# Edge counts by pairs of blocks: one addition over 20 destinations, and half of the source one-hots on ScalarE

**Trace summary.** How to read it: one execution, slowest core, us unless ns; L and a number is a source line. 1 busy time by engine, 2 the same in 40 slices (tenths; PEclk the granted TensorE clock), 3 DMA queues, 4 the chain that set the end, 5 groups by cost and what they waited for, 6 DMA issues and landing times.

```text
span 2563.7 us, 31459 instructions
## 1 busy us (share of the span) xinstructions
PE 2227.0 (87%) x10936; PEld 1622.6 (63%) x10983; DVE 1173.8 (46%) x3135; ACT 459.5 (18%) x652; POOL 947.0 (37%) x1219
## 2 busy tenths in 40 slices
PE   4135777768999999999999999969999999996997
PEld 4102333334644554677777777759999999996776
DVE  6975666664000000133433333346767676762122
ACT  0010110101211100023323233321211111111221
POOL 1299988994101300000000000056666666660200
PEclk9998999999999999999999999979999999997999
DMA  4001111112331232300000001133333333321000
GB/s 104 0 1 52 52 52 52 39 39 72 103 103 39 72 110 62 106 1 1 11 11 1 11 1 40 38 95 104 96 90 97 93 97 92 98 65 34 11 20 20
DMA packets 110245, 139.87 MB, mean 55 GB/s; under 512 B 16113, under 2 KB 95930, under 8 KB 109962
## 3 DMA queue, kind: packets, MB, share of 16 engines
q1 hardware_dynamic: 86842, 79.72, 9.9%
q0 software_dynamic: 19968, 57.96, 8.3%
q10 hardware_dynamic: 3280, 0.21, 0.1%
HBM read 110.69 MB, written 27.16 MB: 54 GB/s over the span
## 4 chain that ended last, share of the span: by engine, by line
PE 80%; DVE 8%; issue 4%; POOL 4%; ACT 2%; DMA 1%; DVEq 1%; SPq 0%; PEld 0%; POOLq 0%; PEldq 0%; ACTq 0%
PE ps L642 23%; PE ps L835 14%; PE ps L852 10%; PE ps L770 7%; PE ps L787 7%; PE ps L810 6%; PE ps L951 3%; PE ps L937 3%; PE ps L662 3%; DVE hbs L1328 2%; PE ps L624 2%; DVE slot L1328 2%; POOL hau L489 2%; POOL hbs L495 1%; PE ps L748 1%
## 5 line engine op out<-in xcount | busy, mean ns | idle before, releaser
L549 POOL DMA_INDIRECT hau<-node_table,idx_src x416 | 395.9, 952 | 991.7 <-issue 870.0
L835 PE MATMUL ps<-hbs,hau 128*128 128x256 f32 x1600 | 407.7, 381 | 0.0
L852 PE MATMUL ps<-hau 128*128 128x192 f32 x1664 | 339.6, 331 | 22.3 <-issue 15.7
L489 POOL TENSOR_SCALAR hau<-iota_w,hau 128x128 bf16<-128x128 f32 x472 | 311.9, 676 | 76.4 <-PE ps L624 44.0
L852 PEld LDWEIGHTS ps<-hau 128*128 128x128 f32 x1664 | 293.8, 192 | 45.9 <-issue 17.0
L835 PEld LDWEIGHTS ps<-hbs,hau 128*128 128x128 f32 x1600 | 295.6, 191 | 22.7
L1514 DVE TENSOR_TENSOR hau<-ps,hau 128x384 f32 x416 | 231.2, 556 | 168.8 <-PE ps L852 156.7
L624 PE MATMUL ps<-hau 128*128 128x300 bf16 x472 | 136.2, 323 | 166.9 <-DVE slot L1328 63.7
L642 PE MATMUL ps<-slot,hau 128*128 128x512 bf16 (+2 forms) x1180 | 238.2, 354 | 3.7 <-DVE slot L1328 2.5
L1469 DVE SCALAR_TENSOR_TENSOR hbs<-ps,rout,hbs 128x256 f32<-128x256 f32 x200 | 88.9, 480 | 324.1 <-PE ps L770 324.1
L624 PEld LDWEIGHTS ps<-hau 128*128 128x128 bf16 x472 | 44.8, 98 | 267.6 <-DVE slot L1328 105.5
(11 more groups left out here) (252 smaller groups left out, 2529.4 us busy)
## 6 DMA issues: line engine op xcount, KB each, us to landing
slot<-counts SPq DMA_DIRECT2D x4, 3200.0 KB, 12.3
hbs<-counts SPq DMA_DIRECT2D x3, 3200.0 KB, 13.1
hau<-node_table,idx_src POOLq DMA_INDIRECT x416, 2.8
counts<-slot SPq DMA_DIRECT2D x2, 3200.0 KB, 11.1
counts<-hbs SPq DMA_DIRECT2D x2, 3200.0 KB, 11.3
hbs<-in_x SPq DMA_DIRECT2D x2, 3072.0 KB
counts<-slot SPq DMA_DIRECT2D x2, 2400.0 KB, 9.6
hbs<-counts SPq DMA_DIRECT2D x2, 2400.0 KB, 10.7
```

What stands on the lines that cost most here:

```text
L489: ins = g.tensor_scalar(src1h[:, m % 2, j, :], iota_w[:, :], srctab[:, t + j:t + j + 1], None, ALU.is_equal)
L549: g.indirect_dma_start(out=ring[:, q % SLOTS, t % 4, :], out_offset=None, in_=node_table[:, :], in_offset=bass.IndirectOffsetOnAxis(ap=idx ...
L835: mm = pe.matmul(ps[:, 4 + tile % 2, 0:D], sums[:, h * RELS + r, p0:p0 + P], rw[h][:, r, :], start=(i == 0), stop=(i == HALVES * RELS - 1))
L852: mm = pe.matmul(ps[:, t % 4, h * MW:(h + 1) * MW], ring[:, q % SLOTS, t % 4, h * P:(h + 1) * P], spots[:, t % MBUF, :], start=True, stop= ...
```

**Old kernel.**

| | before |
|---|---|
| median of 3 runs | 2564.28 us (2562.83 to 2565.35) |
| the profiled execution: time, span | 2565.37 us, 2563.7 us |
| busy in the span: PE, DVE, POOL, ACT | 87%, 46%, 37%, 18% |
| POOL, source one-hots (L489) | 472 of 676 ns |
| PE, products of one-hots (L624) | 472, idle before them 166.9 us |
| DVE, additions to the counts (L1328) | 472 of 300 columns, first at 134.5 us, last at 608.0 us |
| PE, dense products (L642, both buffers) | 2067 records, 353 to 354 ns |

**Task.**

```python
deg = jax.ops.segment_sum(jnp.ones_like(dst, dtype=jnp.float32), dst, num_segments=n_nodes)
deg_inv_sqrt = jnp.where(deg > 0, jax.lax.rsqrt(jnp.maximum(deg, 1.0)), 0.0)
norm = deg_inv_sqrt[src] * deg_inv_sqrt[dst]
...
h = x @ W
msg = h[src] * norm[:, None]
out = jax.ops.segment_sum(msg, dst, num_segments=n_nodes)
return out + b
```

**Change tried.** Two blocks of edges now share one area of 25 x 20 counts. The even block's product writes all 500 columns and the odd block's is accumulated into 300 of them, at an offset between 0 and 8 that PE reads from a table (`pair_tab`). DVE adds the area once per pair. The key one-hots are made per pair, in four buffers instead of two, and with gaps of 8 columns that POOL clears once. The one-hot of the odd block's source is made by ACT, as Relu(1 - |w - source|) in two steps; POOL makes that of the even block. PE multiplies the first pair of a quad after the third of a tile's six dense products, the second behind the sixth. Left out of this diff are places where the new window width and semaphore counts take over the old ones.

```diff
@@ -57,7 +57,10 @@
 KEYS = TILES * WIN
-AW = 4 * P + 2 * WIN
+QW = 20
+AW = 4 * P + 2 * QW
+KBUF = 4
 PARTS = 3
...
@@ -179,9 +182,10 @@
     made = union[:, 3072:7168]
-    src1h = made[:, 0:512].bitcast(BF16).rearrange("p (s j w) -> p s j w", s=2, j=4)
-    key1h = made[:, 512:1712].bitcast(BF16).rearrange("p (s a w b) -> p s a w b", s=2, a=2, b=2)
-    iota_key = made[:, 2912:3212].bitcast(FP16).rearrange("p (w b) -> p w b", b=2)
+    src1h = made[:, 0:512].bitcast(BF16).rearrange("p (s j w) -> p s j w", s=KBUF, j=2)
+    key1h = made[:, 512:2512].bitcast(BF16).rearrange("p (s t w b) -> p s t w b", s=KBUF, t=TILES, b=2)
+    off_src = made[:, 2512:2768].rearrange("p (s w) -> p s w", s=2)
+    iota_key = made[:, 2912:3212].bitcast(FP16).rearrange("p (t w b) -> p t w b", t=TILES, b=2)
     keytab = made[:, 3212:3420].bitcast(FP16)
...
@@ -464,9 +472,10 @@
         ins.then_inc(limits_set, 1)
-        g.iota(iota_key[:, :, :], [[1, KEYS], [0, 2]], base=0, channel_multiplier=0,
+        g.iota(iota_key.rearrange("p t w b -> p (t w) b"), [[1, KEYS], [0, 2]], base=0, channel_multiplier=0,
                allow_small_or_imprecise_dtypes=True).then_inc(tables_made, 1)
         g.tensor_copy(ident_bf[:, :], ident[:, :]).then_inc(tables_made, 1)
+        g.memset(made[:, 512:2512], 0.0).then_inc(tables_made, 1)
...
@@ -482,13 +491,14 @@
-        def source_columns(m, t):
-            if m >= 2:
-                g.wait_ge(quad_mm, 4 * (m - 1))
-            for j in range(4):
-                ins = g.tensor_scalar(src1h[:, m % 2, j, :], iota_w[:, :], srctab[:, t + j:t + j + 1], None,
-                                      ALU.is_equal)
-            ins.then_inc(src_1h, 1)
+        def source_columns(c, k):
+            for p in range(2):
+                m, t = 2 * (Q0[c] + k) + p, 4 * (QLO[c] + k) + 2 * p
+                if m >= KBUF:
+                    g.wait_ge(pair_mm, m - KBUF + 1)
+                g.tensor_scalar(src1h[:, m % KBUF, 0, :], iota_w[:, :], srctab[:, t:t + 1], None,
+                                ALU.is_equal).then_inc(src_1h, 1)
...
@@ -613,35 +622,48 @@
-        def quad(c, k):
-            m = Q0[c] + k
+        second = [None]
+        def pair(c, k, p):
+            m = 2 * (Q0[c] + k) + p
+            if p == 0:
+                i = 2 * (QLO[c] + k)
+                _, second[0] = nc.values_load_multi_w_load_instructions(
+                    pair_tab[0:1, i:i + 2], engines=(mybir.EngineType.PE,), min_val=0, max_val=QW - WIN,
+                    skip_runtime_bounds_check_because="clamped to the window when the table is made")
             pe.wait_ge(src_1h, m + 1)
+            pe.wait_ge(src_act, m + 1)
             pe.wait_ge(key_1h, m + 1)
-            for j in range(4):
-                i = 4 * m + j
-                if i >= 2:
-                    pe.wait_ge(added, i - 1)
-                pe.matmul(ps[:, 6 + j % 2, 0:KEYS], src1h[:, m % 2, j, :],
-                          key1h[:, m % 2, j // 2, :, j % 2], start=True, stop=True).then_inc(quad_mm, 1)
+            if m >= 2:
+                pe.wait_ge(added, m - 1)
+            both = ps[:, 6 + m % 2, 0:TILES * QW]
+            pe.matmul(both, src1h[:, m % KBUF, 0, :], key1h[:, m % KBUF, :, :, 0].rearrange("p t w -> p (t w)"),
+                      start=True, stop=False, skip_group_check=True)
+            pe.matmul(both.rearrange("p (t w) -> p t w", w=QW)[:, :, bass.ds(second[0][p], WIN)],
+                      src1h[:, m % KBUF, 1, :], key1h[:, m % KBUF, :, 0:WIN, 1],
+                      start=False, stop=True, skip_group_check=True).then_inc(pair_mm, 1)
...
             if n < STRIPS:
-                pe.wait_ge(added, 4 * Q0[n + 1])
+                pe.wait_ge(added, 2 * Q0[n + 1])
             elif n % STRIPS >= 2:
...
-        def dense_tile(n, i, closed):
+        def dense_tile(n, i, closed, between=None):
             l, c = n // STRIPS, strip(n)
...
                     mm = pe.matmul(s_bank(n, h)[:, 0:CN[c]], h_in[l][:, t, q, h * P:(h + 1) * P],
-                                   counts[n % 2][:, t, WIN:WIN + CN[c]], start=(i == 0 and q == 0),
+                                   counts[n % 2][:, t, QW:QW + CN[c]], start=(i == 0 and q == 0),
                                    stop=(closed and i == TILES - 1 and q == PARTS - 1), skip_group_check=not closed)
+                    if between and (q, h) == (1, 0):
+                        between()
             if i % 5 == 4:
...
@@ -702,16 +724,19 @@
             for k in range(QN[0]):
-                quad(0, k)
+                for p in range(2):
+                    pair(0, k, p)
             for n in range(TURNS):
...
                 for i in range(TILES):
-                    dense_tile(n, i, True)
+                    if 6 <= i < 6 + quads:
+                        dense_tile(n, i, True, lambda: pair(n + 1, i - 6, 0))
+                        pair(n + 1, i - 6, 1)
+                    else:
+                        dense_tile(n, i, True)
                     if i == 3 and n:
                         y_products(n - 1)
-                    if 6 <= i < 6 + quads:
-                        quad(n + 1, i - 6)
                 dense_end(n)
...
@@ -985,11 +1010,28 @@
+        def source_columns(c, k):
+            for p in range(2):
+                m, t = 2 * (Q0[c] + k) + p, 4 * (QLO[c] + k) + 2 * p + 1
+                if m >= KBUF:
+                    act.wait_ge(pair_mm, m - KBUF + 1)
+                act.activation(off_src[:, m % 2, :], iota_w[:, :], ACT.Abs, bias=minus_src[:, t:t + 1]).then_inc(
+                    off_steps, 1)
+                act.wait_ge(off_steps, m + 1)
+                act.activation(src1h[:, m % KBUF, 1, :], off_src[:, m % 2, :], ACT.Relu, bias=1.0,
+                               scale=-1.0).then_inc(src_act, 1)
+        act.wait_ge(plan_ready, 1)
+        act.activation(minus_src[:, :], srctab[:, :], ACT.Copy, scale=-1.0).then_inc(consts, 1)
+        act.wait_ge(consts, 15)
         for k in range(TILES):
...
                 mid_part(k - 1, first_rows[:, k - 1, :], h_in[0][:, k - 1, :, :])
+            if k < QN[0]:
+                source_columns(0, k)
         mid_part(TILES - 1, first_rows[:, TILES - 1, :], h_in[0][:, TILES - 1, :, :])
...
@@ -1058,9 +1100,14 @@
                 evacuate(n - 1)
+            quads = QN[n + 1] if n + 1 < STRIPS else 0
+            for k in range(min(quads, 2)):
+                source_columns(n + 1, k)
             for u in range(tiles):
                 gelu(n - 1, u)
-            for k in range(2 * tiles):
+            for k in range(max(quads - 2, 2 * tiles)):
+                if k + 2 < quads:
+                    source_columns(n + 1, k + 2)
                 if k < tiles:
...
@@ -1216,24 +1263,34 @@
         once.done(v.tensor_scalar(tmpci[:, 1, :], tmpci[:, 2, :], 7, None, ALU.arith_shift_right))
-        v.wait_ge(tables_made, 2)
+        once.done(v.tensor_copy(base_2, base_t))
+        first, later = base_t.rearrange("p (m b) -> p m b", b=2)[:, :, 0], base_2.rearrange(
+            "p (m b) -> p m b", b=2)[:, :, 1]
+        once.done(v.scalar_tensor_tensor(out=later, in0=first, scalar=float(QW - WIN), in1=later, op0=ALU.add,
+                                         op1=ALU.min))
+        once.done(v.tensor_tensor(later, first, later, ALU.max))
+        v.tensor_tensor(pair_tab[:, :], later[0:1], first[0:1], ALU.subtract)
+        v.wait_ge(tables_made, 3)
         v.tensor_copy(srctab, tmpci[:, 0, :])
...
                                          op0=ALU.mult, op1=ALU.add))
-        v.tensor_tensor(keytab, tmpc[:, 1, :], base_t, ALU.subtract)
+        v.tensor_tensor(keytab, tmpc[:, 1, :], base_2, ALU.subtract)
         for c in range(STRIPS):
-            lo, hi = 4 * QLO[c], 4 * (QHI[c] + 1)
-            once.done(v.tensor_scalar(tmpc[0:1, 0, lo:hi], base_t[0:1, lo:hi], float(WIN - CS[c] * P), 0.0,
+            lo, hi = 2 * QLO[c], 2 * (QHI[c] + 1)
+            once.done(v.tensor_scalar(tmpc[0:1, 0, lo:hi], first[0:1, lo:hi], float(QW - CS[c] * P), 0.0,
                                       ALU.add, ALU.max))
-            once.done(v.tensor_scalar(off_tab[:, 4 * Q0[c]:4 * Q0[c + 1]], tmpc[0:1, 0, lo:hi], float(CW[c] + WIN),
+            once.done(v.tensor_scalar(off_tab[:, 2 * Q0[c]:2 * Q0[c + 1]], tmpc[0:1, 0, lo:hi], float(CW[c] + QW),
                                       None, ALU.min))
...
         v.tensor_tensor(wide[:, 1, :], top_t[0:1, :], high_t[0:1, :], ALU.is_ge)
-        once.done(v.tensor_tensor(wide[:, 2, :], top_t[0:1, :], base_t[0:1, :], ALU.subtract))
+        once.done(v.tensor_tensor(wide[:, 2, :], top_t[0:1, :], base_2[0:1, :], ALU.subtract))
+        once.done(v.tensor_tensor(wide[:, 0, :], wide[:, 0, :], wide[:, 1, :], ALU.add))
+        once.done(v.tensor_tensor(wide[:, 1, :], base_t[0:1, :], base_2[0:1, :], ALU.is_lt))
         once.done(v.tensor_tensor(wide[:, 0, :], wide[:, 0, :], wide[:, 1, :], ALU.add))
...
@@ -1302,31 +1359,39 @@
             for u in range(CT[c]):
```

(97 more changed lines are left out.)

**Estimate beforehand.** DVE and POOL were taken to set the pace while PE waits. 95 us from 100 quads and 15 us from the first strip, less some 4 us given back, made 2564 - 106 = 2458 us, range 2434 to 2496 us.

**After the run.** New time over old: 0.9511, so faster.

The changed kernel takes 2438.85 us (median of 4 runs, 2438.42 to 2440.71) against 2564.82 us before (2562.83 to 2565.62): 126.0 us less, a ratio of 0.9511 with a 95% interval of 0.9495 to 0.9528. The profiled execution's span fell from 2563.7 to 2437.0 us.

What follows compares the result with a forecast made beforehand.

Steps and rivals of the forecast that it cites:

- The rounds: Tile-and-quad rounds making the next strip's counts beside dense products: 0.95 us off each of 100 quads, 95 us.
- An addition of 500 columns: DVE's addition of counts, two per quad after the change: at most 0.78 us each, by size.
- The reading that each of the four additions before was held 0.20 us by the last one: DVE in a 3.23 us round before: four additions of 0.47 us, each held 0.20 us by the one before.
- a DVE round: DVE's work per quad, two additions with a half-size key comparison between them: about 2.1 to 2.4 us.
- PE was put at 2.1 to 2.3 us: PE's round: two 500-column and two 300-column products, about 0.8 us, beside the dense tile.
- ACT was put at 1.6 to 2.0 us a quad: ACT's two dependent steps per odd one-hot, at most 0.49 us each; more in four splitting rounds per strip.
- POOL was put at 1.31 us: POOL keeps two source one-hots per quad, 1.31 us, where four took 2.62 us.
- The first strip: Counts of the first strip, POOL alone the limit (75.60 of 78 us busy): 0.85 us off 18 quads, 15 us.
- What is given back: Longer planning on DVE and PE's register loads cost some 4 us; behind the counts nothing returns the gain.
- the longer planning: Planning on DVE, which with PE's register loads gives back some 4 us.
- 2.25 us as the common time of a round: Rounds making counts after the change: all engines land near 2.25 us, against 3.23 us before.
- The way to a slower end: Abs and Relu each forcing an ACT table load: quads about 6.9 us, 3000 us total; chance of slower 0.03.

**Why the prediction was right, and which of its sizes were off.**

**Main cause.** In the stage that makes the edge counts beside the dense products, a round of one tile and one quad took 3.12 to 3.24 us, while PE's own work in it fills 2.02 us (1.70 us in turns 4 and 5, with dense products of 384 columns). DVE's four additions held it there: in each of the 100 quads behind the first strip PE's third and fourth product began 0.06 us behind the end of an addition, while the one-hots lay ready. POOL's four source one-hots, with the splitting of rows, stood right beside them. The change halves the number of both. With ACT's one-hots alone, and four additions, the round stayed at 3.13 us and the kernel took 2545.29 us; with the paired additions alone, and all one-hots on POOL, POOL held the rounds at 2.31 us, and at 3.47 us where it also splits rows, and the kernel took 2515.51 us. Both together let the rounds fall to PE's own 2.02 us in turn 0, to 2.02 to 2.06 us in most later rounds without splitting, and to 2.31 us where POOL splits rows. In these later turns PE waits for DVE's additions still, in 123 of 162 pairs. The kernel fell from 2564.82 to 2438.85 us.

**The rounds.** The forecast took 0.95 us off each of 100 quads, 95 us, with all engines near 2.25 us. It was 1.08 us each, 107.7 us. The mechanism was right, DVE and POOL setting the pace and PE waiting; the engines' times were set too high:

- An addition of 500 columns was put at 0.78 us at most, the 300-column time scaled by size. It takes 0.67 us: 200 columns more cost 0.20 us, so 0.17 of the 0.47 us are fixed (an estimate from these two rows). The reading that each of the four additions before was held 0.20 us by the last one is right for three of them; the comparison stood in front of the fourth. An addition and a comparison now take 0.97 us where nothing stretches them (268.56 to 269.53 us in the last section's rows), so a DVE round is 1.94 us, not 2.1 to 2.4. The Trainium skill, "VectorE: DVE Perf Modes", section "The TRN2 errata", has (N + 151) / 0.96 ns for an fp32 addition; an estimate by it is 0.47 us for 300 and 0.68 us for 500 columns, and the rows, 0.47 and 0.67 us, agree.
- PE was put at 2.1 to 2.3 us and needs 2.02 us: in turn 0 a pair takes 0.35 us from its start to the next dense product (0.8 us were set down for two), and three dense products 0.65 us. Its register loads for the second product's place leave no idle time in the round.
- ACT was put at 1.6 to 2.0 us a quad from the time of a 256-column step. The steps of 128 columns take 0.40 and 0.31 us, and a pair follows the last one after 0.64 us where nothing waits (262.83 to 263.47 us in the timeline): 1.3 us.
- POOL was put at 1.31 us for its two one-hots, with nothing for splitting or for what splitting does to DVE. With one splitting step of 0.66 us that would be 1.97 us, but a round with splitting took 2.31 us, as comparison and one-hots are stretched there. This error ran against the other three and hid a part of them.

**The first strip.** The forecast was 0.85 us off each of 18 quads, 15 us. From the first product of one-hots (134.0 us before, 135.5 after) to the first dense product it was 18.0 us, 1.0 us a quad, and POOL stayed the limit as said. Before the change that stage ends at 202.0 us and not at about 212 us, to which the rows behind the forecast reach; in its 68 us POOL was busy for 65.66 us, so the reading of POOL as its limit holds.

**What is given back.** Some 4 us were set down for the longer planning; the first product of one-hots came 1.5 us later. Nothing behind the counts returned the gain: turn 6 takes 22.37 us in both, and the 14 turns behind it differ by 0.01 us at most.

The sum is thus 107.7 + 18.0 - 1.45 = 124.3 us by the end of turn 5, where 106 us were forecast. The step that was mis-sized most is the first, by 13 us: 2.25 us as the common time of a round, where some 50 rounds took 2.01 to 2.07 us and 35 about 2.31 us.

**The way to a slower end** that the forecast named was a table load for each of ACT's steps. It did not come: one load of 1283 ns in the 310 us of the turns with counts. The Trainium skill, "ScalarE: Activation LUTs", section "Table sets: the hidden batching unit", has relu, copy and abs in every set; the trace agrees, as Gelu, Copy, Abs and Relu take turns there with that one load.

What the prediction did not say is how little either part would bring alone. It named DVE and POOL as setting the pace together; the two runs of the parts show this for the rounds in which POOL splits rows, while in those without splitting DVE's additions alone were the limit, and POOL's one-hots stood at 2.31 us.

**What to carry to other kernels.**

When two engines fill a round to nearly the same height, the relief of one shows little, and a trial of one part alone misleads: here the paired additions alone brought 49.6 us, the one-hots on ACT alone 19.8 us, and both 126.0 us. Before a change, set down for each engine its own work in a round, stage by stage; the gain is the distance down to the next limit, here PE at 2.02 us in turn 0, and for most pairs of the later turns DVE itself. Busy engines need not be the ones that PE waits for: the start of a product, set beside the end of the addition and of the one-hots that it needs, tells which. A chain of small additions that wait for each other is shortened by fewer and larger ones with independent work between them: by the rows, three waits of 0.20 us a round went, and 0.54 us of addition (four of 0.47 us against two of 0.67 us). Which of the two matters more no run shows.

**What the runs showed of the hardware.**

A source one-hot on POOL (128 columns) has no fixed price. After the change it takes 0.60 us in the rounds of turn 0; where POOL splits rows too, two take 1.70 us. DVE's comparison (600 columns) is stretched in the same rounds, and its addition is not. The timeline after, in turn 1:

```profile
268.56 0.67 DVE L1380 TENSOR_TENSOR slot<-ps,slot 128x500 f32 x1
...
269.15 0.45 DVE L1370 TENSOR_TENSOR hau<-hau 128x600 bf16<-128x600 f16 x1
...
269.38 0.38 PE L641 MATMUL ps<-hau 128*128 128x500 bf16 x1
...
269.53 0.67 DVE L1380 TENSOR_TENSOR slot<-ps,slot 128x500 f32 x1
...
270.12 0.84 DVE L1370 TENSOR_TENSOR hau<-hau 128x600 bf16<-128x600 f16 x1
...
270.38 0.38 PE L641 MATMUL ps<-hau 128*128 128x500 bf16 x1
```

Both products of PE start right behind an addition, 0.15 and 0.18 us after its end. The comparison, which reads two operands in SBUF, takes 0.45 or 0.84 us, as POOL's reading instructions meet it; the addition, with one operand in PSUM, takes 0.67 us each time. The stretched comparison begins 0.16 us into a splitting step of POOL (269.96 to 270.62 us) and ends 0.34 us behind it, and the next addition follows it, at 270.88 us: 1.35 us behind the last one in place of 0.97 us. The Trainium skill, "SBUF — State Buffer", section "Who interferes with whom", says that a DVE instruction with two SBUF inputs contends with a GpSimd instruction that reads SBUF, and calls the ports that they share an exclusive lock. The trace agrees in which of DVE's instructions is stretched. Standing beside each other is not enough for it, however: with the paired additions and all one-hots on POOL, comparisons of 0.48 to 0.54 us ran beside one-hots of 0.60 us where no rows were split. No run here took the overlap away to measure it by itself, and none shows which of POOL and DVE gives the pace to the other. It bears on the change, since the rounds with splitting work take 2.31 us, with neither POOL nor DVE ever idle, and not PE's 2.02 us: with 0.60 us a one-hot POOL would need about 1.9 us (an estimate from two one-hots and one splitting step of 0.66 us), and DVE 1.94 us.
